# Cross attention by pairs of key chunks in a decoder layer on eight cores

### What does this kernel compute?

```python
x = x + attn(layernorm(x))                 # self attention, 16 heads, decay by distance
q = heads(layernorm(x) @ Wq); k = heads(ctx @ Wk); v = heads(ctx @ Wv)   # 16 heads of 32
a = softmax(einsum('bhqd,bhkd->bhqk', q, k) * 32**-0.5)   # 100 queries x 722 keys
x = x + einsum('bhqk,bhkd->bhqd', a, v) @ W_proj + b_proj
x = x + ffn(layernorm(x))                  # 16 experts, top 6, all experts computed densely
```

### Which lines change?

The four slots of the exponentials and their low parts become one tensor each. At every even step TensorE makes the scores of two chunks one after the other, in banks 4 and 5, once the exponentials of the pair before are done; ScalarE takes each exponential over both banks in one instruction of 2 x 400 columns, and GpSimd subtracts over 2 x 400. The values are multiplied two steps behind instead of three. In the last chunk of a unit, whose keys are 82, all 128 rows are now read. The turning of the maxima moves from the end of a unit's fourth step to its fifth, ahead of that step's fill and behind the scores of the fifth and sixth; ScalarE's copy of them moves from before the fifth step's exponential to before the sixth step's evacuations.

```diff
@@ -45,7 +45,7 @@
 EPS = 1e-10
 BIG = 3.0e38
 PR = 4
-PV_LAG = PR - 1
+PV_LAG = PR // 2
 NRAW = 4
 ESLOTS = 7
 BANKS = 8
@@ -247,8 +247,8 @@
         keys_place = cursor[0]
         KS = ring("KS", 2, [SROWS + 1, HB, 2, S], F16)
         QS = at("QS", [SROWS + 1, HB, KD, NTK], F16)
-        P32 = ring("P32", PR, [P, HB * T], F32)
-        P_hi, P_lo = ring("P_hi", PR, [P, HB * T + PADQ], F16), ring("P_lo", PR, [P, HB * T + PADQ], F16)
+        P32 = at("P32", [P, PR, HB * T], F32)
+        P_hi, P_lo = pair("P", [P, PR, HB * T + PADQ])
         end = cursor[0]
         cursor[0] = keys_place
         ew[6] = pair("ew6", [P, KD, D])
@@ -575,9 +575,8 @@
 
             pool.wait_ge(o1_mm, LB)
             pool.memset(VA[1][:, :, :, HD:HD + 1], 1.0).then_inc(pad_set, 1)
-            for r in range(PR):
-                pool.memset(P_hi[r][:, HB * T:], 0.0).then_inc(pad_set, 1)
-                pool.memset(P_lo[r][:, HB * T:], 0.0).then_inc(pad_set, 1)
+            pool.memset(P_hi[:, :, HB * T:], 0.0).then_inc(pad_set, 1)
+            pool.memset(P_lo[:, :, HB * T:], 0.0).then_inc(pad_set, 1)
             for b in range(LB):
                 add_bias(ln2, b, pb_row)
 
@@ -590,10 +589,11 @@
 
             for n in range(NSTEP):
                 u, c = n // NC, n % NC
-                r, m = n % PR, CS[c]
-                pool.wait_ge(p_exp, n + 1)
-                pool.tensor_tensor(P_lo[r][0:m, 0:HB * T], P32[r][0:m, :], P_hi[r][0:m, 0:HB * T],
-                                   ALU.subtract).then_inc(p_los, 1)
+                if c % 2 == 0:
+                    two = slice(n % PR, n % PR + 2)
+                    pool.wait_ge(p_exp, n // 2 + 1)
+                    pool.tensor_tensor(P_lo[:, two, 0:HB * T], P32[:, two, :], P_hi[:, two, 0:HB * T],
+                                       ALU.subtract).then_inc(p_los, 1)
                 if c == PV_LAG and u > 0:
                     add_parts(u - 1)
                 for chunk in SPLIT_AT.get((u, c), []):
@@ -814,13 +814,14 @@
             max_out(0)
             for n in range(NSTEP):
                 u, c = n // NC, n % NC
-                r, m = n % PR, CS[c]
-                if c == 4 and u + 1 < NU:
+                if c == HB + 1 and u + 1 < NU:
                     max_out(u + 1)
-                act.wait_ge(st_mm, n + 1)
-                need(act, pv_mm, n - PR + 1)
-                act.activation(P_hi[r][0:m, 0:HB * T], bank(4 + n % 2, m, HB * T), ACT.Exp, scale=SCALE)
-                act.activation(P32[r][0:m, :], bank(4 + n % 2, m, HB * T), ACT.Exp, scale=SCALE).then_inc(p_exp, 1)
+                if c % 2 == 0:
+                    two, scores = slice(n % PR, n % PR + 2), psum[:, 4:6, 0:HB * T]
+                    act.wait_ge(st_mm, n + 2)
+                    need(act, pv_mm, n - PR + 2)
+                    act.activation(P_hi[:, two, 0:HB * T], scores, ACT.Exp, scale=SCALE)
+                    act.activation(P32[:, two, :], scores, ACT.Exp, scale=SCALE).then_inc(p_exp, 1)
                 evacuate((u, c))
                 if c == 5 and u > 0:
                     attended_again_hi(u - 1)
@@ -1427,17 +1427,17 @@
                 b, f = u // KD, u % KD
                 m, r = CS[c], n % PR
                 if n == 0:
-                    pe.wait_ge(pad_set, 2 + 2 * PR)
+                    pe.wait_ge(pad_set, 4)
                 if f == 0:
                     filled(pe, ("V", b, c))
                 if c == 0:
                     need(pe, at_lo, u - 1)
-                pe.wait_ge(p_los, n + 1)
+                pe.wait_ge(p_los, n // 2 + 1)
                 for j in range(HB):
                     h, o, q = f * HB + j, j * VW, slice(j * T, j * T + P)
-                    pe.matmul(psum[:, 6 + u % 2, o:o + VW], P_hi[r][0:m, q], VA[b][0:m, c, h, :],
+                    pe.matmul(psum[:, 6 + u % 2, o:o + VW], P_hi[0:m, r, q], VA[b][0:m, c, h, :],
                               start=(c == 0 and j == 0), stop=False, skip_group_check=True)
-                    mm = pe.matmul(psum[:, 6 + u % 2, o:o + HD + 1], P_lo[r][0:m, q], VA[b][0:m, c, h, 0:HD + 1],
+                    mm = pe.matmul(psum[:, 6 + u % 2, o:o + HD + 1], P_lo[0:m, r, q], VA[b][0:m, c, h, 0:HD + 1],
                                    start=False, stop=(c == NC - 1), skip_group_check=True)
                 mm.then_inc(pv_mm, 1)
 
@@ -1455,29 +1455,31 @@
             pe.wait_ge(ones_ld, 32)
             for n in range(NSTEP):
                 u, c = n // NC, n % NC
-                b, f, m = u // KD, u % KD, CS[c]
+                b, f = u // KD, u % KD
                 if c == 0:
                     pe.wait_ge(max_ev, u + 1)
 
-                need(pe, p_exp, n - 1)
-                for j in range(HB):
-                    mm = pe.matmul(psum[0:m, 4 + n % 2, j * T:j * T + T],
-                                   KS[u // 2 % 2][:, j, u % 2, c * P:c * P + m], QS[:, j, f, tokens(b)],
-                                   start=True, stop=True)
-                mm.then_inc(st_mm, 1)
+                if c % 2 == 0:
+                    need(pe, p_exp, n // 2)
+                    for k in (c, c + 1):
+                        for j in range(HB):
+                            mm = pe.matmul(psum[0:CS[k], 4 + k % 2, j * T:j * T + T],
+                                           KS[u // 2 % 2][:, j, u % 2, k * P:k * P + CS[k]], QS[:, j, f, tokens(b)],
+                                           start=True, stop=True)
+                        mm.then_inc(st_mm, 1)
                 if c < HB and u + 1 < NU:
                     scores_for_max((u + 1) * HB + c)
                 if c == 5 and u > 0:
                     turn_attended(u - 1)
                 if n >= PV_LAG:
                     weighted_values(n - PV_LAG)
+                if c == HB and u + 1 < NU:
+                    turn_max(u + 1)
                 fill((u, c))
                 if (u, c) in IDLE_AT:
 
                     filled(pe, FILL[FILL_NO["T", 0] - 2])
                     keep_warm(fill_bank(("T", 0)), nT_hi, IDLE_PRODUCTS)
-                if c == HB - 1 and u + 1 < NU:
-                    turn_max(u + 1)
             for n in range(NSTEP - PV_LAG, NSTEP):
                 weighted_values(n)
             fill("tail1")
```

### What did one profiled run look like?

The page is one execution under the profiler, slowest core; times in us unless marked ns, Lnnn a source line. Parts: engine busy times, 40 slices in busy tenths (PEclk is TensorE's granted clock), DMA queues, the critical chain, the costliest instruction groups (busy, mean ns, idle before and its releaser), DMA issues.

```text
span 257.2 us, 6391 instructions; the slowest of 8 cores (252.3 to 257.2 us)
## 1 busy us (share of the span) xinstructions
PE 226.3 (88%) x2567; PEld 173.5 (67%) x2567; DVE 174.3 (68%) x314; ACT 150.9 (59%) x369; POOL 129.8 (50%) x133
## 2 busy tenths in 40 slices
PE   7497799999999799898898966898879698999994
PEld 3385347555585566575565645797769598999994
DVE  2748489585452656868786887676635894999633
ACT  2767897994462166787967877569533460943000
POOL 5098806603162023565655554446699208218682
PEclk9889799999999999999999999599999799999999
DMA  6999663302997992019917990000577068670001
GB/s 145 312 276 357 237 232 118 115 0 53 122 334 107 121 262 108 3 33 121 300 50 105 190 363 11 3 0 3 97 212 313 9 117 317 223 293 0 3 0 64
DMA packets 11752, 36.83 MB, mean 143 GB/s; under 512 B 5506, under 2 KB 6274, under 8 KB 8778
## 3 DMA queue, kind: packets, MB, share of 16 engines
q1 hardware_dynamic: 11724, 36.44, 52.8%
HBM read 30.96 MB, written 0.42 MB: 122 GB/s over the span
## 4 chain that ended last, share of the span: by engine, by line
PE 59%; ACT 11%; DVE 10%; DMA 9%; issue 4%; SPq 3%; POOL 2%; ACTq 0%; DVEq 0%; POOLq 0%
PE psum L1215 45%; DMA raw<-ctx 7%; PE psum L1414 3%; DVE negm L1072 3%; PE psum L1421 3%; ACT P_hi L822 2%; DMA QS<-qx_hi 2%; ACT P L823 2%; PE psum L1464 2%; PE psum L1261 2%; POOL P_lo L595 2%; ACT ew_hi L642 2%; PE psum L1438 2%; DVE ew_lo L856 1%; ACT probs L718 1%
## 5 line engine op out<-in xcount | busy, mean ns | idle before, releaser
L595 POOL TENSOR_TENSOR P_lo<-P,P_hi 128x400 f16<-128x400 f32 (+1 forms) x48 | 45.7, 953 | 52.1 <-ACT P L823 51.8
L1215 PE MATMUL psum<-nT_lo,ew_hi 128*128 128x100 f16 (+1 forms) x368 | 69.0, 228 | 1.0 <-issue 1.0
L1215 PE MATMUL psum<-nT_hi,ew_hi 128*128 128x100 f16 (+1 forms) x368 | 68.9, 228 | 0.5 <-DVE gateT L1007 0.5
L1215 PE MATMUL psum<-nT_hi,ew_lo 128*128 128x100 f16 (+1 forms) x368 | 68.9, 228 | 0.0
L856 DVE SCALAR_TENSOR_TENSOR ew_lo<-raw,ew_hi 128x512 f16<-128x512 f32 x64 | 49.3, 809 | 9.5 <-ACT ew_hi L642 9.4
L642 ACT ACTIVATE ew_hi<-raw 128x512 f16<-128x512 f32 x64 | 37.5, 628 | 17.1 <-DMA raw<-expert_w 11.6
L609 POOL TENSOR_TENSOR acc<-acc,tmp 128x800 f32<-128x800 f32 (+1 forms) x15 | 25.0, 1665 | 26.4 <-DVE tmp L969 24.7
L1215 PEld LDWEIGHTS psum<-nT_hi,ew_lo 128*128 128x128 f16 x368 | 37.0, 101 | 1.1 <-issue 1.1
L1215 PEld LDWEIGHTS psum<-nT_hi,ew_hi 128*128 128x128 f16 x368 | 37.1, 101 | 0.7 <-DVE gateT L1007 0.6
L1215 PEld LDWEIGHTS psum<-nT_lo,ew_hi 128*128 128x128 f16 x368 | 37.0, 100 | 0.1
L1072 DVE TENSOR_REDUCE negm<-psum 100x1 f32<-100x722 f32 x32 | 29.0, 906 | 9.5 <-PE psum L1414 9.2
(11 more groups left out here) (157 smaller groups left out, 506.2 us busy)
## 6 DMA issues: line engine op xcount, KB each, us to landing
raw<-expert_w SPq DMA_DIRECT2D x16, 1024.0 KB, 13.0
raw<-xqkv_w SPq DMA_DIRECT2D x3, 1024.0 KB, 9.7
raw<-ctx SPq DMA_DIRECT2D x4, 722.0 KB, 9.0
KS<-k_hi SPq DMA_DIRECT2D x8, 361.0 KB, 6.8
raw<-qkv_w SPq DMA_DIRECT2D x2, 1024.0 KB, 12.0
KS<-k_lo SPq DMA_DIRECT2D x4, 361.0 KB, 9.9
raw<-qkv_w SPq DMA_DIRECT2D x2, 512.0 KB, 7.1
raw<-out_w SPq DMA_DIRECT2D x1, 1024.0 KB, 6.2
```

What stands on the lines that cost most here:

```text
L595: pool.tensor_tensor(P_lo[r][0:m, 0:HB * T], P32[r][0:m, :], P_hi[r][0:m, 0:HB * T], ALU.subtract).then_inc(p_los, 1)
L1215: mm = pe.matmul(dst, a, b, start=(n == 0), stop=(n == 3 * KD - 1), skip_group_check=parts > 1)
```

### What were the times without the change?

| | |
|---|---|
| median of 3 runs | 261.86 us (258.31 to 264.12) |
| the profiled execution's own time | 258.97 us |
| its span on the slowest core | 257.2 us |
| cores | 252.3 to 257.2 us, granted clock 0.965 to 0.991 |
| TensorE busy | 226.3 us (88%) |
| VectorE busy | 174.3 us (68%) |
| ScalarE busy | 150.9 us (59%) |
| GpSimd busy | 129.8 us (50%) |

### Did it help?

Run time went up by 0.82%.

| | median | range | ratio to the kernel before, 95% interval |
|---|---|---|---|
| before | 262.45 us | 258.31 to 274.04, 12 runs | |
| after | 260.37 us | 259.61 to 262.77, 12 runs | 1.0082 (1.005 to 1.0114) |
| after, once more, beside its variants | 261.8 us | 260.75 to 263.81, 6 runs | 1.0125 (1.0064 to 1.0186) |

The change made the kernel 0.8% slower, about 2.1 us (0.0082 x 262). The profiled execution of the changed kernel took 260.48 us, with a span of 258.7 us on the slowest core.

What follows compares the result with a forecast made beforehand. TensorE was taken to bound the kernel, busy 11.26 of 12 us in the attention steps. The sum was 261.9 + 3.2 (waits at pairs) + 0.9 (last pair) = 266 us, range 257 to 273 us.

Steps and rivals of the forecast that it cites:

- the cause it named: Attention steps: values come two steps (3.6 us) behind instead of three (5.4 us), so the slack of over 3 us is gone.
- largest term: Attention units: TensorE waits 0.3 us at two of three pairs, less 0.15 us for shorter exponentials: 0.45 us x 7 units = 3.2 us.
- the smaller term at the end: End of the last unit: the last pair is exponentiated and subtracted whole before its values, about 0.9 us more.
- Widths: ScalarE and GpSimd, per pair: 800-column exponential some 0.94 us, ScalarE 1.88 us instead of 2.03; subtraction 1.67 us instead of 2 x 0.95.
- the way to a faster kernel: Unit boundaries: low-part waits hide behind fill products, the chain shortens; 0.9 us a unit, about 254 us; chance 0.15 faster by over 2%.
- the 0.66 us of idle time: TensorE in one unit of six steps taking 10.78 us: about 0.66 us is idle, at the unit's boundary.

### Why the prediction came out right, and where it did not

The forecast was 266 us from 261.9, 1.6% slower; measured was 0.8% slower (1.005 to 1.0114), once more it was 1.25% (1.0064 to 1.0186). The side holds, and so does the cause it named (less distance between a low part and its values); the place and most sizes do not. Its largest term, 3.2 of 4.1 us, measured nothing. The total came out on the right side by the smaller term at the end and by costs that it lacked, and so in part by luck.

**The main cause.** The values follow two steps behind instead of three. This one part, put alone into the kernel before, made it 0.73% slower (1.0029 to 1.0117), where the whole change, measured beside it on the same chip, made it 1.25% slower. The means of the executions compared were 258.9 us before, 260.6 with the distance alone and 262.0 with the whole change: the distance is 1.7 of the 3.1 us, and the pairs with the rest of the change 1.4 us (0.1 to 2.7).

Most of it is lost in the last two of eight units: these took 21.2 us before, 22.7 with the distance alone and 23.2 with the whole change (mean of the eight cores of a trace). In these two units the value products waited 1.0 us a core for low parts before, 1.9 with the distance alone and 3.1 with the whole change; in the last one TensorE has no maxima to make any more and little fill. The clock has a share as well: the mean granted clock over the two units was 0.92, 0.87 and 0.89. On cores with about 0.92 they took 21.1, then 21.7 to 22.2, then 22.3 to 22.9 us. So at an equal clock the distance costs 0.6 to 1.1 of its 1.5 us and the whole change 1.2 to 1.8 of its 2.0. The rest goes with the clock, and no run shows why that was lower. Only the whole change loses 1.0 us more behind the last values (6.3 us up to the residual, where it was 5.3 before and with the distance alone). The shorter distance also moved the division by the sums ahead of the gates, whose wait grew from 0.52 to 1.06 us with the distance alone (core 6). With pairs, moving the division back gained nothing; with single steps this was not tested.

**Widths.** Forecast: 0.94 us for an exponential over 800 columns, 1.67 us for the subtraction. Measured: 0.84 and 1.73 us. The first was worked out from a copy over 512 columns (628 ns), which is another instruction; the exponential at two lengths, 507 ns for 400 columns and 838 for 800, gives 0.83 ns a column. The Trainium skill, "ScalarE: Activation LUTs", section "What ACT_TABLE_LOAD costs", states 186 ns + 0.833 ns a column for an ACTIVATE with immediate scale and bias. That gives an estimate of 852 ns for 800 columns and 519 for 400, and the trace agrees within 3%. So a pair saved ScalarE 0.35 us, not 0.15.

**A wait of 0.3 us at two of three pairs in each unit, 3.2 us in all.** This step failed. From the first maximum to the start of unit seven the kernel took 76.9 us before and 76.6 and 76.5 us in two traces after. The waits for low parts in these units came to 0.18 and 0.46 us, in two places (core 6), and to 0.6 us a core on average. At the units' boundaries time was won instead: TensorE's wait for the first maximum fell from 0.94, 0.77 and 0.74 us to 0.27, 0.34 and 0.55 us in three units (core 6). The later turn of the maxima pays for this: with the turn alone put back to its old place the kernel took 270.62 us, 3.8% more than the kernel before. The prediction had this trade as the way to a faster kernel, and in these units it was a draw. The 0.9 us a unit that it gave for that way is more than the 0.66 us of idle time that it had found in a unit, and over seven or eight units it makes 255.6 or 254.7 us, not 254.

**0.9 us at the end, as the last pair is exponentiated and subtracted whole.** This was mis-sized: units seven and eight took 2.0 us more, and in the last one the first pair is waited for too (1.35 us), not only the last (1.83 us where it was 0.96). Behind it comes a term that was missing: on four of eight cores the next 48 products took 3.4 to 3.7 us instead of 2.1, at a granted clock of 0.59 (for the most part the lower of its two levels, 1.2 and 2.4 GHz), after TensorE had been busy for 4.7 of the 8 us ahead of it (core 6), with the two waits of 1.35 and 1.83 us in them. Eight products whose result nobody read, put into that idle time, brought it back to 2.1 us on all cores. The kernel with them still measured 1.0059 times the kernel before (1.0021 to 1.0097), and the last part of its program took 65.3 us where two traces of the change have 64.0 and 64.7. So the clock's share in the measured loss is open. One more reading stays open in part: with the last unit alone back in single steps the kernel measured 0.9977 (0.9931 to 1.0023), as if all were won, but its trace has 23.7 us for units seven and eight, no less than the change. GpSimd's subtraction in two instructions of 400 columns, measured beside it at 0.998, gained nothing when it was measured again beside its own base. The kernel before had a mean of 260.2 us beside the first two and 257.9 beside the repeat, on one chip, so that ratios from different groups can differ by almost 1%.

**What did not cause it.** One thing looked like a cause in the trace. These are GpSimd's subtraction and a split on VectorE, in the timeline of the changed kernel:

```profile
125.06 1.70 POOL L595 TENSOR_TENSOR P_lo<-P,P_hi 128x800 f16<-128x800 f32 x1 [0.66 <-ACT P L824]
...
125.53 1.78 DVE L857 SCALAR_TENSOR_TENSOR ew_lo<-raw,ew_hi 128x512 f16<-128x512 f32 x1 [1.45 <-ACT ew_hi L642]
...
127.40 0.68 DVE L857 SCALAR_TENSOR_TENSOR ew_lo<-raw,ew_hi 128x512 f16<-128x512 f32 x1
```

A split that takes 0.68 us by itself takes 1.78 us when GpSimd has begun first, and ends 0.55 us after it. The Trainium skill, "SBUF — State Buffer", section "Who interferes with whom", states that a VectorE instruction with two inputs in SBUF contends with a GpSimd instruction that reads SBUF, and that the ports they share are an exclusive lock. The trace agrees: both read SBUF, and the split ends only behind the subtraction. But this is not the loss. The changed kernel with the division by the sums moved back to its old step measured 1.0103 times the kernel before, and with the subtraction in two instructions of 400 columns as well 1.0118, on one chip. Moving the division back gained nothing either: TensorE then waited 1.81 us for the first low part of the last unit instead of 1.35. Pairs with the values three steps behind, in four slots, took 270.64 us, 3.2% more than before, as the exponentials then wait for the values (19 of ScalarE's waits on core 6 end with value products, where in the changed kernel they ended with the scores).

### What carries over to other kernels?

When stages are merged to save fixed costs, look at the last rounds of the loop, where the engine that bounds it has run out of other work: a shorter distance between producer and consumer cost little in the full rounds here and showed there. Count the slots with the distance: four slots in pairs leave room for a distance of two, and asking for three without more slots took the kernel from 1.25% to 3.2% above the kernel before. A wait removed ahead of another wait of the same engine can just lengthen the second (1.35 to 1.81 us here), so test a suspected cause beside its own base in one group of measurements and on one chip.

### What did the runs show of the hardware?

A VectorE split with two inputs in SBUF took 1.78 us instead of 0.68 when GpSimd's subtraction had begun first. Shorter GpSimd instructions hardly changed the mean: with the subtraction in halves VectorE's splits went from 879 to 867 ns, and the subtraction itself took 1,034 ns for 400 columns against 953 in the kernel before; whether VectorE holds it up in turn was not tested. VectorE's maxima, which read PSUM, kept 903 to 906 ns throughout. An exponential over 800 columns took 838 ns and one over 400 took 507. Keeping TensorE busy through one idle stretch removed the half clock right behind it (2.1 us instead of 3.4 to 3.7 for 48 products), and no gain in the kernel's time was measured.
